# Graph attention with 16 heads on one core: combine steps two pairs later, six pairs compared ahead of an evacuation, TensorE's loop over heads written out

## The chip, the core and the metric

The kernel runs on one NeuronCore of a Trainium2 chip. The metric is the device time of one execution in microseconds (us), the median of several runs. Five engines work in parallel, each through its own list of instructions, and wait for each other on semaphores: PE (TensorE, matmuls; PEld is its loading of weights), DVE (VectorE), ACT (ScalarE), POOL (GpSimd) and SP (SyncE, here only a queue that issues DMAs).

## What is computed

A layer of graph attention over 4096 nodes with 16 heads of 64 columns, with a residual and a layer norm around it. The reference, cut to what matters (N = 4096, D_IN = 1024, H = 16, DH = 64, ALPHA = 0.2, MASK_VAL = -65500):

```python
seq = (x @ W_seq).reshape(N, H, DH)
score1 = jnp.einsum('nhd,d->hn', seq, a1)
score2 = jnp.einsum('nhd,d->hn', seq, a2)
scores = score1[:, :, None] + score2[:, None, :]
scores = jax.nn.leaky_relu(scores, negative_slope=ALPHA)
scores = scores + (1.0 - adj)[None, :, :] * MASK_VAL
attn = jax.nn.softmax(scores, axis=-1)
hidden = jnp.einsum('hij,jhd->ihd', attn, seq).reshape(N, D_IN)
hidden = jax.nn.elu(hidden @ W_out + b_out)
x = _layernorm(x + hidden, axis=-1)
```

`adj` is a random 0/1 matrix of 4096 x 4096.

## The kernel before

It has three stages. The first makes `seq`, the scores and a transposed 8-bit copy `adjT` of the adjacency that stays in SBUF. The last multiplies by `W_out` and does the residual and the norm. The change is in the middle one, the attention.

The exponential of a leaky ReLU of a sum splits into products: where the score is positive it is one product of a row factor and a column factor, where it is negative another. So no exponential is taken per element. Each element needs only a sign: for a block of 128 columns j and 1024 rows i the kernel compares the two scores, masks the result with the adjacency, and gets two 0/1-like matrices in fp8, `state` (positive) and `neg` (negative). PE multiplies both by the prepared values `rhs` and adds up in PSUM.

The work is cut into 64 **parts**: 16 heads (H) times NB = 4 groups of 1024 rows. A part has NQ = 16 **pairs** q of column blocks. For each pair:

- ACT compares both blocks of an even pair, and the first of an odd pair (`compare`, L511); DVE compares the other block of an odd pair (L716).
- DVE makes `state` of the pair with one instruction ("pos", `make_pos`, L729) and then `neg` (`make_neg`, L744).
- PE runs 32 matmuls (`mm`, L962): 8 row blocks x 2 column blocks, for `state` and for `neg`.

`state` and `neg` are rings of RING = 8 pairs: pair q may be compared when PE has used pair q - 8, which it tells by `neg_used` and, for the last two pairs of a part, by `bank_ready`.

All 8 PSUM banks hold one part. At a part's end PE does pairs 14 and 15 for the first four banks, tells `bank_ready`, then for the other four. ACT empties each half into `ev` (`evacuate`, L536) and tells `bank_free`, which PE's next part waits for, half by half. DVE then does eight **combine** steps on `ev` (L756, L760, L765, L769, L772, L776, L781, L784): add high and low halves, scale, add both branches, divide, and split into two f16 parts. They stand between the mask instructions of the next part, by a fixed list in `beside`. When the last is done, SP stores the two parts of the hidden rows to DRAM (`store_hidden`); `evacuate` waits for the stores of the part before.

The order on the engines is written out by hand:

- ACT: `late` pairs 4 to 15 of part g, `early` pairs 0 to 3 of part g + 1, then `evacuate(g)`. A loop over heads with four parts written out in its body, offset by one part.
- DVE: `step` does pairs 3 (AHEAD) to 15 of part g and pairs 0 to 2 of part g + 1, with the combine steps of part g - 1 between them. Behind pair q's `pos` comes the compare of pair q + 1 if that is odd, then the `neg` of pair q - 1, then the combine step listed for q. The same kind of loop.
- PE: an outer loop `hp` over pairs of heads; in its body two inner loops `b` over four parts, one for each of two buffers (`par`) of `rhs`.
- POOL: while head h is worked on it makes the `rhs` of the next head in four chunks, L404 to L416, one for each part; a chunk waits for a load that SP issues behind the part's last compare. PE waits for each chunk (`rhs_made`).
- SP, in this order for each part: `next_row` (wait for all compares of part g, load the row of scores of part g + 2), the load of POOL's next chunk, `store_hidden(g)`.

A wait written `wait_alone` stands on its own with a count on a spare semaphore; `wait_ge` alone does not.

The functions that the change touches, with the line numbers of the profile:

Of the kernel before, what the change touches and what calls it, by code (L numbers as in the profile page):

```python
# [35 lines left out]
N, D, H = 4096, 1024, 16  # L36
# [5 lines left out]
BLK = 8  # L42
BN = BLK * P
NB = N // BN
G = H * NB
NQ = NT // 2
# [9 lines left out]
AHEAD = 3  # L56
RING = 8
SIDE = BLK // 2


def released(q):
# [8 lines left out]
def build(nc, x, adj, w_seq, a1, a2, w_out, b_out, out):  # L70
# [17 lines left out]
    with ctx:  # L88
# [37 lines left out]
        state = sb("state", [P, RING, 2, BN], U8, ph3)  # L126
        neg = sb("neg", [P, RING, 2, BN], U8, ph3)
# [69 lines left out]
        s = type("Sems", (), {n: sem(n) for n in names})  # L197
# [11 lines left out]
        def wait_alone(eng, name, semaphore, value):  # L209
            eng.wait_ge(semaphore, value)  # L210
            eng.sem_inc(tally[name], 1)
# [231 lines left out]
        def _(act):  # L443
# [70 lines left out]
            def pairs(g, head, slot_row, qs):  # L514
                for q in qs:
                    if q == 0:
                        act.wait_ge(s1row_loaded[slot_row], row_loads(g, slot_row))
                    if q >= RING:
                        wait_alone(act, "act", s.neg_used, (NQ - 3) * g + released(q - RING))
                    elif not (isinstance(g, int) and g == 0):  # L520
                        was = q - RING + NQ
                        if was < NQ - 2:
                            wait_alone(act, "act", s.neg_used, (NQ - 3) * (g - 1) + released(was))
                        else:
                            wait_alone(act, "act", s.bank_ready, 2 * g)
                    compare(slot_row, head, 2 * q, q % RING, 0)
                    if q % 2 == 0:
                        compare(slot_row, head, 2 * q + 1, q % RING, 1)
# [14 lines left out]
            act.wait_ge(s.expin_made, 4)  # L543
            nc.scalar.activation(rowA, rowA, ACT.Exp).then_inc(s.exp_made, 1)
            nc.scalar.activation(rowC, rowC, ACT.Exp).then_inc(s.exp_made, 1)
            early, late = range(4), range(4, NQ)
            pairs(0, 0, 0, late)
            pairs(1, 0, 1, early)
            evacuate(0)
            with act.Fori(0, H - 1) as hd:  # L550
                for b in range(1, NB + 1):
                    g, n = hd * NB + b, b + 1
                    head, part = hd + b // NB, b % NB
# [27 lines left out]
        def _(dve):  # L581
# [101 lines left out]
            for br in range(2):  # L683
                n = 1 + 3 * br
# [65 lines left out]
            def combine(step, g, head, part):  # L750
                at = 6 * g
                rows = bass.ds(part * BLK, BLK)
                hl = ev.rearrange("p k b c -> p (k b) c")
                if step == 0:
                    dve.wait_ge(s.bank_free, 2 * (g + 2))
                    nc.vector.tensor_tensor(hl[:, :, 0:V1], hl[:, :, 0:V1], hl[:, :, V1:V2], ALU.add)\  # L756
                        .then_inc(s.mix_step, 1)
                elif step == 1:
                    dve.wait_ge(s.mix_step, at + 1)
                    nc.vector.tensor_tensor(ev[:, :, :, 0:V1], ev[:, :, :, 0:V1],  # L760
                                            row2[:, :, head, rows].rearrange("p b k -> p k b").unsqueeze(3)
                                            .to_broadcast([P, BLK, 2, V1]), ALU.mult).then_inc(s.mix_step, 1)
                elif step == 2:
                    dve.wait_ge(s.mix_step, at + 2)
                    nc.vector.tensor_tensor(ev[:, :, 0, 0:V1], ev[:, :, 0, 0:V1], ev[:, :, 1, 0:V1], ALU.add)\  # L765
                        .then_inc(s.mix_step, 1)
                elif step == 3:
                    dve.wait_ge(s.mix_step, at + 3)
                    nc.vector.reciprocal(den[:, 0, :], ev[:, :, 0, DH]).then_inc(s.mix_step, 1)  # L769
                elif step == 4:  # L770
                    dve.wait_ge(s.mix_step, at + 4)
                    nc.vector.tensor_scalar(den[:, 1, :], den[:, 0, :], amax[:, bass.ds(head, 1)], H_SCALE,  # L772
                                            ALU.mult, ALU.mult).then_inc(s.den_step, 1)
                elif step == 5:
                    dve.wait_ge(s.den_step, 4 + g)
                    nc.vector.tensor_tensor(ev[:, :, 0, 0:DH], ev[:, :, 0, 0:DH],  # L776
                                            den[:, 1, :].unsqueeze(2).to_broadcast([P, BLK, DH]), ALU.mult)\
                        .then_inc(s.mix_step, 1)
                elif step == 6:
                    dve.wait_ge(s.mix_step, at + 5)  # L780
                    nc.vector.tensor_copy(hid_part[0], ev[:, :, 0, 0:DH]).then_inc(s.mix_step, 1)  # L781
                elif step == 7:
                    dve.wait_ge(s.mix_step, at + 6)
                    nc.vector.tensor_tensor(hid_part[1], ev[:, :, 0, 0:DH], hid_part[0], ALU.subtract)\  # L784
                        .then_inc(s.hout_made, 1)


            def beside(q, done):

                if done is not None:  # L790
                    if AHEAD <= q < AHEAD + 3:
                        combine(q - AHEAD, *done)
                    elif q == AHEAD + 3:
                        combine(3, *done)
                        combine(4, *done)
                    elif AHEAD + 3 < q <= AHEAD + 6:
                        combine(q - AHEAD + 1, *done)

            def masks(pairs, done=None):
                if pairs[0][-1] % 2 == 1:  # L800
# [18 lines left out]
            with dve.Fori(0, H - 2) as hd:  # L819
                for b in range(1, NB + 1):  # L820
                    g, n, m = hd * NB + b, b + 1, b - 1
                    step(g, hd + b // NB, b % NB, b % 2, (hd + n // NB, n % NB, n % 2),
                         (g - 1, hd, m))
            for g in range(G - 2 * NB + 1, G):
                head, b = g // NB, g % NB
# [53 lines left out]
        def _(pe):  # L879
# [81 lines left out]
            def mm(k, m, sl, jj, par, j, br, start, stop):  # L961
                return nc.tensor.matmul(ps[:, k, br * V2:(br + 1) * V2],  # L962
                                        m[:, sl, jj, k * P:(k + 1) * P].bitcast(F8),
                                        rhs[:, par, j, br, :], start=start, stop=stop,
                                        skip_group_check=True)


            def chunk_made(hp, par, c):
                wait_alone(pe, "pe", s.rhs_made, NB * (2 * hp + par) + c + 1)

            def whole_pairs(q0, h, par, start, stop):

                for k in range(h * SIDE, (h + 1) * SIDE):
                    for br, m in enumerate((state, neg)):
                        for q in (q0, q0 + 1):
                            for jj in range(2):
                                last = mm(k, m, q % RING, jj, par, 2 * q + jj, br,
                                          start and br == 0 and q == q0 and jj == 0,
                                          stop and br == 1 and q > q0 and jj == 1)
                return last  # L980

            pe.wait_ge(s.first_made, 2)
            with pe.Fori(0, H // 2) as hp:
                for par in range(2):
                    with pe.Fori(0, NB) as b:
                        g = (2 * hp + par) * NB + b

                        chunk_made(hp, par, 0)
                        wait_alone(pe, "pe", s.neg_made, NQ * g + 2)
                        for h in range(2):  # L990
                            wait_alone(pe, "pe", s.bank_free, 2 * g + h + 1)
                            last = whole_pairs(0, h, par, True, False)
                        last.then_inc(s.neg_used, 1)
                        for q in range(2, NQ - 2):
                            sl = q % RING
                            if q % (NQ // NB) == 0:
                                chunk_made(hp, par, q * NB // NQ)
                            wait_alone(pe, "pe", s.pos_made, NQ * g + q + 1)
                            for jj in range(2):
                                for k in range(BLK):  # L1000
                                    last = mm(k, state, sl, jj, par, 2 * q + jj, 0, False, False)
                            wait_alone(pe, "pe", s.neg_made, NQ * g + q + 1)
                            for jj in range(2):
                                for k in range(BLK):
                                    last = mm(k, neg, sl, jj, par, 2 * q + jj, 1, False, False)
                            last.then_inc(s.neg_used, 1)

                        wait_alone(pe, "pe", s.neg_made, NQ * (g + 1))
                        for h in range(2):
                            last = whole_pairs(NQ - 2, h, par, False, True)  # L1010
                            last.then_inc(s.bank_ready, 1)

            def output_tile(t, r, u):
                pe.wait_ge(hT_loaded[u], 2 * (r + 1) * DMA)
# [34 lines left out]
```

## Time and profile before

| what | value |
|---|---|
| median of 3 runs | 2844.15 us (2842.79 to 2850.01) |
| profiled execution | 2854.74 us |
| its span, first to last instruction | 2853.0 us |
| mean granted TensorE clock | 0.986 |
| PE busy | 94% |
| DVE busy | 84% |
| ACT busy | 74% |
| POOL busy | 22% |

The profile is one execution. Its times count from the first instruction. An engine's busy time counts its instructions on data, not its waits and branches; a busy PE is not PE at its peak. The attention stage runs from about 495 us to 2504 us of the span; its first part (part 0) ends at about 533 us. In lists of waits "issue" means that the engine waited for nothing that the profile shows.

### The profile page before, as it was taken

How to read it: one execution, taken by the hardware profiler on the slowest of the kernel's cores; microseconds unless marked ns; L12 is line 12 of the kernel's file. 1: busy time of each engine (PE TensorE's matmuls, PEld its weight loads, DVE VectorE, ACT ScalarE, POOL GpSimd, SP SyncE). 2: the span in 40 equal slices, each digit the busy share in tenths (PEclk: the TensorE clock that was granted, in tenths of full speed). 3: DMA queues.
4: the chain of work that ended last, by engine and by line, in shares of the span. 5: the costliest groups of instructions: out<-in, count | busy, mean ns of one | idle time of the engine just before them, and what ended most of it. 6: DMA issues, size and time to landing. Idle time of an engine off the chain costs nothing.

```text
span 2853.0 us, 95878 instructions
## 1 busy us (share of the span) xinstructions
PE 2668.8 (94%) x37132; PEld 2267.8 (79%) x37132; DVE 2406.3 (84%) x3964; ACT 2105.8 (74%) x2030; POOL 636.5 (22%) x689
## 2 busy tenths in 40 slices
PE   6999997999999999999999999999999999999998
PEld 3555554999999999999999989999998999944443
DVE  6878768999889989998998899899889988856666
ACT  5666555788798888888898888889888888912222
POOL 1422001522222223223222322232223221000000
PEclk9999998999999999999999999999999999999999
DMA  7766663111111111111111111111111110165554
GB/s 220 191 180 173 147 145 102 27 30 35 43 30 31 44 32 30 35 43 30 31 34 43 30 31 35 42 31 31 35 41 31 35 42 24 37 171 153 154 154 125
DMA packets 319615, 205.36 MB, mean 72 GB/s; under 512 B 280848, under 2 KB 281360, under 8 KB 315280
## 3 DMA queue, kind: packets, MB, share of 16 engines
q1 hardware_dynamic: 298512, 127.21, 18.2%
q0 software_dynamic: 7040, 41.95, 7.3%
q10 hardware_dynamic: 13824, 33.56, 3.0%
q8 instruction: 84, 1.38, 0.2%
q14 instruction: 155, 1.27, 0.1%
HBM read 164.13 MB, written 55.31 MB: 77 GB/s over the span
## 4 chain that ended last, share of the span: by engine, by line
PE 62%; issue 20%; DVE 11%; DMA 3%; ACT 2%; SPq 1%; DVEq 1%; POOL 0%; ACTq 0%; POOLq 0%
PE ps L962 52%; DVE state L716 3%; PE ps L896 3%; PE ps L897 3%; PE ps L898 3%; DVE ev L760 2%; DMA adj_in<-in_adj 2%; DVE ev L765 1%; DVE state L729 1%; DVE neg L744 1%; PE ps L909 1%; ACT state L511 1%; DMA adjT<-in_L_gnn_W_seq 1%; DVE prod L614 1%; DVE xT_lo L598 1%
## 5 line engine op out<-in xcount | busy, mean ns | idle before, releaser
L511 ACT ACTIVATE state<-s1row,s 128x1024 int8<-128x1024 f32 x1536 | 1607.0, 1136 | 54.5 <-PE ps L962 27.3
L962 PE MATMUL ps<-rhs,neg 128*128 128x130 f16 x16384 | 1228.5, 220 | 80.9 <-DVE neg L744 79.2
L962 PE MATMUL ps<-rhs,state 128*128 128x130 f16 x16384 | 1227.7, 220 | 40.7 <-issue 25.8
L962 PEld LDWEIGHTS ps<-rhs,neg 128*128 128x128 fp8e4 x16384 | 1005.8, 98 | 99.4 <-issue 98.7
L962 PEld LDWEIGHTS ps<-rhs,state 128*128 128x128 fp8e4 x16384 | 1008.2, 98 | 47.7 <-issue 42.3
L729 DVE SCALAR_TENSOR_TENSOR state<-state,adjT 128x512 uint32<-128x512 uint32 x1024 | 744.3, 727 | 44.8 <-ACT state L511 36.4
L744 DVE TENSOR_SCALAR neg<-state 128x1024 uint16<-128x1024 uint16 x1024 | 458.3, 453 | 0.0
L716 DVE TENSOR_SCALAR state<-s1row,s 128x1024 uint8<-128x1024 f32 x512 | 404.9, 791 | 34.0 <-issue 34.0
L536 ACT ACTIVATE ev<-ps 128x1040 f32<-128x1040 f32 x128 | 132.9, 1038 | 231.6 <-PE ps L962 231.6
L404 POOL TENSOR_TENSOR vcol<-col,ginv 128x16 f32<-128x16 f32 x60 | 15.4, 257 | 1284.3 <-DMA col<-col_d 946.2
L756 DVE TENSOR_TENSOR ev<-ev 128x1040 f32<-128x1040 f32 x64 | 117.4, 1834 | 119.0 <-ACT ev L536 119.0
L896 PE MATMUL ps<-w_hi,xT_hi 128*128 128x512 f16 x512 | 197.3, 385 | 20.0 <-DVE xT_lo L598 17.4
L896 PE MATMUL ps<-o_w,hT_hi 128*128 128x512 f16 x512 | 195.2, 381 | 5.0 <-DMA hT_lo<-hid_d 5.0
L897 PE MATMUL ps<-w_lo,xT_hi 128*128 128x512 f16 x512 | 196.7, 384 | 0.0
L898 PE MATMUL ps<-w_hi,xT_lo 128*128 128x512 f16 x512 | 196.4, 384 | 0.0
L897 PE MATMUL ps<-o_w,hT_hi 128*128 128x512 f16 x512 | 195.1, 381 | 0.0
L898 PE MATMUL ps<-o_w,hT_lo 128*128 128x512 f16 x512 | 195.1, 381 | 0.0
L567 ACT ACTIVATE ebuf<-ebuf 128x512 f32<-128x512 f32 x64 | 40.3, 630 | 170.3 <-DVE ebuf L845 170.3
L416 POOL TENSOR_TENSOR rhs<-vbuf,rhs 128x520 f16<-128x520 f32 x120 | 159.6, 1330 | 21.6 <-POOL rhs L414 21.6
L409 POOL TENSOR_TENSOR vbuf<-stage,vcol 128x512 f32<-128x512 f32 x120 | 159.5, 1329 | 21.4 <-POOL rhs L416 10.7
L447 ACT ACTIVATE adj_in<-adj_in 128x4096 bf16<-128x4096 bf16 x32 | 115.7, 3617 | 46.5 <-DMA adj_in<-in_adj 46.5
L457 ACT ACTIVATE adjT<-ps 128x1024 bf16 (+1 forms) x96 | 98.4, 1026 | 48.0 <-PE ps L909 36.1
(91 smaller groups left out, 1857.7 us busy)
## 6 DMA issues: line engine op xcount, KB each, us to landing
adj_in<-in_adj POOLq DMA_DIRECT2D x32, 1024.0 KB, 9.3
s1row<-s_d SPq DMA_DIRECT2D x63, 512.0 KB, 4.1
xin<-in_x SPq DMA_DIRECT2D x32, 512.0 KB, 8.9
seq_d<-seq_o ACTq DMA_DIRECT2D x64, 256.0 KB, 3.9
hid_d<-ev SPq DMA_DIRECT2D x128, 128.0 KB, 2.7
xres<-in_x SPq DMA_DIRECT2D x32, 512.0 KB, 4.8
out<-ybuf ACTq DMA_DIRECT2D x32, 512.0 KB, 4.8
stage<-seq_d SPq DMA_DIRECT2D x60, 256.0 KB, 3.9
```

What stands on the lines that cost most here:

```text
L409: nc.gpsimd.tensor_tensor(vbuf[:, :, 0:DH], stage[:, :, :], vcol[:, :, br:br + 1].to_broadcast([P, CT, DH]), ALU.mult)\
L416: last = nc.gpsimd.tensor_tensor(rhs[:, par, ts, br, V1:V2], vbuf[:, :, :], rhs[:, par, ts, br, 0:V1], ALU.subtract)
L511: nc.scalar.activation(state[:, slot, jj, :].bitcast(I8), s1row[:, slot_row, :], ACT.Sign, scale=-1.0, bias=ns2[:, head, j:j + 1]).then_in ...
L536: nc.scalar.activation(ev[:, ks, :, :].rearrange("p k b c -> p k (b c)"), ps[:, ks, 0:2 * V2], ACT.Copy).then_inc(s.bank_free, 1)
L716: nc.vector.tensor_scalar(state[:, q % RING, 1, :], s1row[:, row, :], ns2[:, head, 2 * q + 1:2 * q + 2], MASK_ONE, ALU.is_gt, ALU.mult).th ...
L729: nc.vector.scalar_tensor_tensor(out=both, in0=both, scalar=SIGN4, in1=adj_pair(part, q), op0=ALU.bitwise_xor, op1=ALU.bitwise_and)\
L744: nc.vector.tensor_scalar(neg[:, q % RING, :, :].bitcast(U16), state[:, q % RING, :, :].bitcast(U16), SIGN2, 1, ALU.bitwise_and, ALU.logic ...
L756: nc.vector.tensor_tensor(hl[:, :, 0:V1], hl[:, :, 0:V1], hl[:, :, V1:V2], ALU.add)\
L896: nc.tensor.matmul(proj_ps[bank], hi, r_hi[:, k, cs], start=(k == 0), stop=False)
L897: nc.tensor.matmul(proj_ps[bank], hi, r_lo[:, k, cs], start=False, stop=False)
L898: last = nc.tensor.matmul(proj_ps[bank], lo, r_hi[:, k, cs], start=False, stop=(k == KT - 1))
L962: return nc.tensor.matmul(ps[:, k, br * V2:(br + 1) * V2], m[:, sl, jj, k * P:(k + 1) * P].bitcast(F8), rhs[:, par, j, br, :], start=start ...
```

## The change

Three edits.

1. DVE: the list in `beside` starts the combine steps at pair 5 of the step instead of pair 3; their order and number stay.
2. ACT: `early` has six pairs (0 to 5) instead of four, `late` starts at pair 6. The first part's own pairs are still all compared before.
3. PE: the outer loop over pairs of heads is written out in the program, 16 times; the inner loop over the four parts of a head stays a loop. The waits for `rhs_made` are now plain waits for constants.

GpSimd's program and SP's are as before.

```diff
+EARLY = 6
...
-            early, late = range(4), range(4, NQ)
-            pairs(0, 0, 0, late)
+            early, late = range(EARLY), range(EARLY, NQ)
+            pairs(0, 0, 0, range(4, NQ))
             pairs(1, 0, 1, early)
             evacuate(0)
...
             def beside(q, done):
                 if done is not None:
-                    if AHEAD <= q < AHEAD + 3:
-                        combine(q - AHEAD, *done)
-                    elif q == AHEAD + 3:
-                        combine(3, *done)
-                        combine(4, *done)
-                    elif AHEAD + 3 < q <= AHEAD + 6:
-                        combine(q - AHEAD + 1, *done)
+                    for n in {5: [0], 6: [1], 7: [2], 8: [3, 4], 9: [5], 10: [6], 11: [7]}.get(q, []):
+                        combine(n, *done)
...
-            def chunk_made(hp, par, c):
-                wait_alone(pe, "pe", s.rhs_made, NB * (2 * hp + par) + c + 1)
...
-            with pe.Fori(0, H // 2) as hp:
-                for par in range(2):
-                    with pe.Fori(0, NB) as b:
-                        g = (2 * hp + par) * NB + b
-                        chunk_made(hp, par, 0)
-                        wait_alone(pe, "pe", s.neg_made, NQ * g + 2)
+            for head in range(H):
+                par = head % 2
+                with pe.Fori(0, NB) as b:
+                    g = head * NB + b
+                    pe.wait_ge(s.rhs_made, NB * head + 1)
+                    wait_alone(pe, "pe", s.neg_made, NQ * g + 2)
...
-                            if q % (NQ // NB) == 0:
-                                chunk_made(hp, par, q * NB // NQ)
+                        if q % (NQ // NB) == 0:
+                            pe.wait_ge(s.rhs_made, NB * head + q * NB // NQ + 1)
```

The rest of PE's part is the same text one level less deep.

## Rows read from the trace of the kernel before

**Rows 1.** Page, busy time of each engine over the span.
```profile
PE 2668.8 (94%) x37132; PEld 2267.8 (79%) x37132; DVE 2406.3 (84%) x3964; ACT 2105.8 (74%) x2030; POOL 636.5 (22%) x689
```

**Rows 2.** Windows: stage, a DVE step, one at a head's start, two quiet ones.
```profile
core 0: us, PE busy (x) PEld busy (x) DVE busy (x) ACT busy (x) POOL busy (x), PEclk, DMA share, GB/s
533.00:2504.20 1971.20, 1866.83 (x32257) 1842.26 (x32256) 1772.69 (x3015) 1700.96 (x1633) 489.51 (x527) 0.99 0.15 36
...
560.49:591.22 30.73, 29.41 (x515) 29.02 (x513) 27.70 (x50) 27.02 (x26) 8.59 (x9) 1.00 0.15 36
...
621.99:656.83 34.84, 32.17 (x561) 31.67 (x559) 29.92 (x49) 28.22 (x28) 10.61 (x13) 1.00 0.15 33
...
2442.86:2472.01 29.15, 29.15 (x515) 29.01 (x513) 25.46 (x49) 27.02 (x26) 0.00 (x0) 1.00 0.06 9
```

**Rows 3.** Waits in the stage: for whom, us in total, times, longest.
```profile
PE ps L962 <- DVE neg L744: 76.9, 104, 1.6
PE ps L962 <- issue: 25.8, 7, 3.9
...
DVE ev L756 <- ACT ev L536: 111.2, 55, 4.7
DVE state L729 <- ACT state L511: 36.4, 37, 2.9
DVE state L716 <- issue: 34.0, 13, 2.8
...
ACT state L511 <- issue: 26.9, 14, 2.1
```

**Rows 4.** Timeline of PE: start, us, engine line, count, idle before and its releaser.
```profile
562.96 0.22 PE L962 MATMUL ps<-rhs,state 128*128 128x130 f16 x1
...
570.22 1.07 PE L962 MATMUL ps<-rhs,state 128*128 128x130 f16 x16
572.38 1.07 PE L962 MATMUL ps<-rhs,neg 128*128 128x130 f16 x16 [1.09 <-DVE neg L744]
...
624.18 0.39 PE L962 MATMUL ps<-rhs,neg 128*128 128x130 f16 x4
624.51 0.39 PE L962 MATMUL ps<-rhs,state 128*128 128x130 f16 x4
...
749.57 0.39 PE L962 MATMUL ps<-rhs,neg 128*128 128x130 f16 x4
753.66 0.59 PE L962 MATMUL ps<-rhs,state 128*128 128x130 f16 x4 [3.70 <-issue]
...
2416.52 0.39 PE L962 MATMUL ps<-rhs,state 128*128 128x130 f16 x4
...
2424.68 1.07 PE L962 MATMUL ps<-rhs,neg 128*128 128x130 f16 x16
```

**Rows 5.** Windows behind two of PE's stops, columns as in rows 2.
```profile
753.60:756.50 2.90, 2.84 (x27) 2.87 (x28) 2.90 (x4) 2.90 (x4) 2.54 (x3) 0.50 0.00 0
...
1005.10:1009.20 4.10, 4.08 (x44) 4.10 (x45) 4.10 (x4) 3.77 (x4) 3.74 (x4) 0.58 0.02 4
```

**Rows 6.** Timeline of DVE: a normal part, a head's start, a quiet part.
```profile
574.03 0.41 DVE L744 TENSOR_SCALAR neg<-state 128x1024 uint16<-128x1024 uint16 x1
...
625.68 2.04 DVE L756 TENSOR_TENSOR ev<-ev 128x1040 f32<-128x1040 f32 x1 [2.13 <-ACT ev L536]
...
636.96 0.41 DVE L744 TENSOR_SCALAR neg<-state 128x1024 uint16<-128x1024 uint16 x1
...
2417.67 1.24 DVE L756 TENSOR_TENSOR ev<-ev 128x1040 f32<-128x1040 f32 x1 [2.48 <-ACT ev L536]
...
2425.32 0.42 DVE L744 TENSOR_SCALAR neg<-state 128x1024 uint16<-128x1024 uint16 x1
```

**Rows 7.** Timeline of ACT: the evacuation of the first half, quiet part.
```profile
2444.00 1.04 ACT L536 ACTIVATE ev<-ps 128x1040 f32<-128x1040 f32 x1 [1.41 <-PE ps L962]
```

**Rows 8.** Timeline of SP: stores of a hidden part, load of a row.
```profile
580.04 1.02 SPq L273 DMA_DIRECT2D hid_d<-ev  x2
...
586.47 0.37 SPq L258 DMA_DIRECT2D s1row<-s_d  x1
```

More of the change, by code:

```diff
@@ L982, in _ @@
             pe.wait_ge(s.first_made, 2)
-            with pe.Fori(0, H // 2) as hp:
-                for par in range(2):
-                    with pe.Fori(0, NB) as b:
-                        g = (2 * hp + par) * NB + b
-                        chunk_made(hp, par, 0)
-                        wait_alone(pe, "pe", s.neg_made, NQ * g + 2)
-                        for h in range(2):
-                            wait_alone(pe, "pe", s.bank_free, 2 * g + h + 1)
-                            last = whole_pairs(0, h, par, True, False)
-                        last.then_inc(s.neg_used, 1)
-                        for q in range(2, NQ - 2):
-                            sl = q % RING
-                            if q % (NQ // NB) == 0:
-                                chunk_made(hp, par, q * NB // NQ)
[L998 to L1011, printed above, removed]
@@ new lines, in _ @@
+            for head in range(H):
[4 more added lines that the diff above has]
+                    wait_alone(pe, "pe", s.neg_made, NQ * g + 2)
+                    for h in range(2):
+                        wait_alone(pe, "pe", s.bank_free, 2 * g + h + 1)
+                        last = whole_pairs(0, h, par, True, False)
+                    last.then_inc(s.neg_used, 1)
+                    for q in range(2, NQ - 2):
+                        sl = q % RING
+                        if q % (NQ // NB) == 0:
+                            pe.wait_ge(s.rhs_made, NB * head + q * NB // NQ + 1)
+                        wait_alone(pe, "pe", s.pos_made, NQ * g + q + 1)
+                        for jj in range(2):
+                            for k in range(BLK):
+                                last = mm(k, state, sl, jj, par, 2 * q + jj, 0, False, False)
+                        wait_alone(pe, "pe", s.neg_made, NQ * g + q + 1)
+                        for jj in range(2):
+                            for k in range(BLK):
+                                last = mm(k, neg, sl, jj, par, 2 * q + jj, 1, False, False)
+                        last.then_inc(s.neg_used, 1)
+                    wait_alone(pe, "pe", s.neg_made, NQ * (g + 1))
+                    for h in range(2):
+                        last = whole_pairs(NQ - 2, h, par, False, True)
+                        last.then_inc(s.bank_ready, 1)
```

## The prediction, made before the change was run

> **What bounds the kernel now.** I read the page's busy shares first, then the attention stage by itself (63 of its 64 parts, from 533.0 us to 2504.2 us), then who waits for whom there, then single parts in the timelines. Over the whole run PE is busy 94%, DVE 84%, ACT 74% [rows 1]: three engines close enough together that a share decides nothing. The stage is two thirds of the span [rows 2], and it is all that the change touches.
>
> What would it last if PE never waited? The last three parts answer that: there GpSimd has no more values to make, DVE and ACT have left their loops, and PE has no idle time at all. A part there takes 29.15 us [rows 2]. 63 x 29.15 = 1836 us, against 1971: 135 us are lost in the stage, and they are the pot. The waits name most of it [rows 3]: 76.9 us for `neg` from DVE (104 times), and 25.8 us "issue" (7 times). A listed wait is smaller than its loss: the batch due at 571.13 (0.91 after 570.22) began at 572.38, a loss of 1.25 for 1.09 listed [rows 4]. With 0.2 us more for each of 104 waits, `neg` is 98 us. The 7 issue idles stand where the outer loop on PE, two heads a turn, jumps back: PE gets four more matmuls at 749.57 and the next at 753.66 [rows 4], and behind the stop the granted clock is 0.50 for 2.9 us, behind another 0.58 for 4.1 us [rows 5], that is 1.2 GHz instead of 2.4 for most of the time. That costs (1-0.50) x 2.9 = 1.5 us and (1-0.58) x 4.1 = 1.7 us more. Together 3.7 + 0.2 + 1.5 = 5.4 us each, 38 us for seven. 98 + 38 = 136: the pot is explained.
>
> Why does `neg` come late, by a little, once a part? In a quiet part (start 2416.52) PE wants the `neg` of pair 5 one batch pair after that of pair 4 (2424.68), so at 2426.49; DVE finished it at 2425.74 [rows 4, 6]: 0.75 us to spare. In a part with GpSimd at work the same `neg` is finished 574.44 - 562.96 = 11.5 us after the part's start, not 9.2; where a head begins 637.37 - 624.51 = 12.9 us. DVE is slowed by 2.3 and 3.6 us, more than it has to spare. The reason is in the busy time of a DVE step: 25.45 us quiet, 27.70 with GpSimd, 29.92 at a head's start, for the same instructions [rows 2].
>
> **The change, part by part.**
> *Combines two pairs later, six pairs compared ahead.* No instruction is added or removed; 8 combine instructions and 3 ACT compares per part change places. The last part's order is telling: evacuation, combine 0, pos, compare, neg, combine 1, and so on. After the change DVE does the same sequence, but with pairs 6, 7, 8 where 4, 5, 6 stood, because pairs 4 and 5 are compared ahead of the evacuation, and DVE does them while it now waits for the evacuation. So every `neg` behind the combines is ready at the same distance from the part's start, but PE wants it two pairs later. A pair is (2424.68 - 2416.52) / 4.5 = 1.81 us of PE, so 0.75 to spare becomes 0.75 + 3.63 = 4.4 us. That covers 2.3 and, by 0.7, also 3.6. Gain of this step: up to 98 us, less what part 0 and starts of heads keep.
>
> What hides the moved work: DVE's wait for the evacuation, 2.48 us in a quiet part [rows 6], takes two pos, one compare and two neg, 0.6 + 0.6 + 0.7 + 0.3 + 0.3 = 2.5 us by the distances between their starts. If that cover is gone (DVE arrives late), combine 0 is late by as much and the 4.4 us shrink. On ACT the three compares cost 3 x 1.04 = 3.1 us before the evacuation and save the same behind it; ACT's 1.41 us of idle in a quiet part [rows 7] stay. But pairs 4 and 5 may only be compared when PE has used pairs 12 and 13 of the part before: the last compare can start 1.81 us before the first half is ready and lasts 1.04, so it hides with 0.8 to spare. Nothing else is queued behind it on ACT but the evacuation, for which PE and DVE would wait.
>
> Combine 7 moves from beside pair 9 to beside pair 11, some 2.5 us. Behind it on SP stand the two stores of the hidden part (580.04) and then the next row's load (586.47) [rows 8]: 6.4 us lie between them, so the load stays where it is. The next evacuation waits for the stores; they are issued 17 us into a part of 30.7, so 20 us still leave it 9.
>
> *PE's loop written out.* It removes the seven jumps back; from any head to the next PE now falls through. The trace of before has that too, between the two heads of a turn: from 624.18 to 624.51 PE passes from one head's loop to the next with a step of 0.33 [rows 4], 0.1 more than inside a part. So 38 us go. The jumps within a head stay; none of them shows an idle. The wait for GpSimd's values loses its separate count, which I take as 0: in this stage the view lists nothing for PE but the two waits above.
>
> The Trainium skill, Runtime: NRT & Kernel Launch, "Instruction fetch mechanics", says that a taken jump out of the two pages held stalls on a fetch. The seven idles agree; by that rule the 48 jumps inside the heads, over a body of 512 matmuls and as many weight loads, would stall too, before and after alike, and the pot would be larger by 259 us. The trace lists no such idle, so the measurement decides: 0 here.
>
> **What ends last then.** DVE's own need: 1971.2 - 111.2 - 36.4 (its waits for ACT) = 1824 us [rows 2, 3], its 34.0 us of loop stalls included. That is only 12 us under PE's 1836. And the idle time that it now fills lies mostly beside GpSimd: busy time above quiet is 1772.7 - 63 x 25.45 = 169 us, over 489.5 us of GpSimd less about 134 of DVE's idle, 0.48 us per us. Filling the 134 costs up to 64 more: 1888. So the stage takes between 1836 (PE ends last) and 1888 (DVE ends last); the pair of them is so even that I take the middle, 1862, a gain of 109 us. The ACT loop stall (26.9 us in 14 [rows 3], 2 us each) lies inside the 4.4 us of margin. The profiled execution took 2854.74 us (span 2853.0), 10.6 above the median 2844.15; taken off the median: 2844 - 109 = 2735.
>
> **The rivals.**
> *A, contention follows.* If GpSimd came to cost DVE in every part what it does at a head's start, 29.92 - 25.45 = 4.5 us, DVE needs 1824 - 169 + 60 x 4.5 = 1925 us: gain 46, 2798. For it: DVE would now work in nearly all of GpSimd's time. Against: a head's start is the dearest step in the trace. The Trainium skill, SBUF — State Buffer, "Who interferes with whom", speaks of one shared port pair with an exclusive lock, the loser blocked for the whole instruction; that is this rival's mechanism, and combine 0, 1.24 us in a quiet part and 2.04 at a head's start [rows 6], agrees with it.
> *B, fetch at each new head.* The written-out heads are each first visits; if all 15 passages stalled like the seven: 2735 + 15 x 5.4 = 2816, less what DVE catches up meanwhile. Against: the passages at 624.5 and seven like it stall nothing.
> *C, slower.* Bodies at 16 places instead of 2: if the jumps inside a head (3 a head, 48) began to stall, 48 x 5.4 = 259 us: 2735 + 259 = 2994. It decides from 109 / 5.4 = 20 jumps on. Against: neither of the two places stalls now.
> *D, ACT late.* If the compares of pairs 4 and 5 wait longer than the 0.8 us, PE waits for freed banks, by up to one compare, 63 x 1.04 = 66: 2801; a whole 1.7 us a part would eat everything.
> *E, it does not do what it says.* The `neg` waits only move to pairs 6 to 8 and keep their size; the loop's 38 remain: 2806.
>
> **How the numbers follow.** Forecast 0.65 (its own range 2709, PE's floor, to 2761, DVE's ceiling); A 0.13, B 0.06, C 0.05, D 0.05, E 0.06. 2705 (the floor less 4 for the spread of runs) to 2800 holds the forecast, most of A and part of B, D and E: some 0.8. A measurement here tells 0.3%, 9 us. Slower is C, 0.05; within 0.3% half of D, 0.03; faster the rest, 0.92.
>
> **What would show it.** Right: no issue idle on PE; `neg` waits under 25 us outside part 0; DVE's wait for the evacuation falls from 111 us to under 60 while its busy time rises above 1773; parts near 29.5 us. Wrong: waits of PE for ACT (D), for issue at 15 or 48 places (B, C), or DVE idle as before with `neg` waits at pairs 6 to 8 (E). The prediction fails most likely by DVE's need, which nothing in the trace of before fixes better than 1824 to 1925.

## The result, and the profile after

The changed kernel takes 2769.76 us (median of 4 runs, 2767.28 to 2776.45), against 2847.08 us for the kernel before (4 runs): ratio 0.9733, 95% interval 0.9708 to 0.9757, faster by 77 us. The forecast was 2735, faster by 109; the time lies inside the range of 2705 to 2800, but above the forecast's own range of 2709 to 2761.

The two profiled executions differ by more, 2854.74 and 2767.28. 11.7 us of that lie ahead of the change: the first matmul of the attention stage starts at 483.1 us instead of 494.8, though no edit touches the first stage. Within the stage, parts 1 to 63 go from 1971.2 us [rows 2] to 1896.0 us: 75 us, which agrees with the medians.

First the page's busy shares of the changed kernel, which answer to [rows 1]. DVE gains five points, PE two.

```profile
PE 2654.8 (96%) x37132; PEld 2254.5 (82%) x37132; DVE 2466.2 (89%) x3964; ACT 2121.5 (77%) x2030; POOL 648.5 (23%) x689
```

Then its windows, with the columns of [rows 2]: the stage from part 1 on, and one normal step of DVE.

```profile
521.10:2417.10 1896.00, 1859.22 (x32257) 1832.24 (x32253) 1832.48 (x3014) 1713.07 (x1629) 501.34 (x528) 1.00 0.16 37
...
577.37:607.19 29.82, 29.43 (x515) 29.08 (x513) 29.66 (x49) 27.36 (x26) 8.55 (x9) 1.00 0.17 36
```

The normal step is the thing to look at: DVE is busy 29.66 of 29.82 us. It has no idle time left, and PE, which needs 29.15, follows DVE's pace. Before, the same step took 30.73 with DVE busy 27.70 [rows 2]: DVE was not full then, it was late at one place. Now it is full. DVE's busy time in the whole stage rose from 1772.7 to 1832.5 us for the same instructions.

The waits in the same stretch, for PE, DVE and ACT, answer to [rows 3].

```profile
PE ps L958 <- DVE neg L745: 34.7, 128, 1.3
...
DVE state L717 <- issue: 33.6, 13, 2.7
DVE state L730 <- ACT state L512: 5.4, 8, 0.9
DVE ev L757 <- ACT ev L537: 4.7, 3, 1.6
...
ACT state L512 <- PE ps L958: 61.3, 163, 0.7
ACT state L512 <- issue: 26.8, 14, 2.2
```

PE's issue idles are gone. DVE's wait for the evacuation fell from 111.2 to 4.7 us. ACT now waits 163 times for PE to free a place in the ring, so ACT is as far ahead as it may be. DVE's waits for others come to 10.1 us, apart from its 33.6 us of loop stalls. PE's waits for `neg`, with 0.2 us more for each of 128, are 34.7 + 25.6 = 60 us, and that is 1896 - 1836, the whole rest of the pot.

Last, ACT's evacuations of the first half of a part, two in a row across a place where the loops of DVE and ACT jump back:

```profile
637.02 1.04 ACT L537 ACTIVATE ev<-ps 128x1040 f32<-128x1040 f32 x1 [0.61 <-PE ps L958]
...
668.34 1.04 ACT L537 ACTIVATE ev<-ps 128x1040 f32<-128x1040 f32 x1 [0.61 <-PE ps L958]
```

A normal part takes 29.8 us, this one 31.3. Where the new contention went is seen by DVE's lines over the whole run (mean ns of one in the last number before the bar), before and then after:

```profile
L729 DVE SCALAR_TENSOR_TENSOR state<-state,adjT 128x512 uint32<-128x512 uint32 x1024 | 744.3, 727 | 44.8 <-ACT state L511 36.4 <-DVE rhs L692 0.3
...
L756 DVE TENSOR_TENSOR ev<-ev 128x1040 f32<-128x1040 f32 x64 | 117.4, 1834 | 119.0 <-ACT ev L536 119.0
```

```profile
L730 DVE SCALAR_TENSOR_TENSOR state<-state,adjT 128x512 uint32<-128x512 uint32 x1024 | 835.3, 821 | 13.2 <-ACT state L512 5.4 <-DVE rhs L693 0.3
...
L757 DVE TENSOR_TENSOR ev<-ev 128x1040 f32<-128x1040 f32 x64 | 89.2, 1393 | 14.9 <-ACT ev L537 14.9
```

The first combine step moved out of GpSimd's time (1.83 to 1.39 us, 28 us in all), the pos instructions moved into it (0.73 to 0.82, 91 us). Laid over each other, the instructions of DVE and of GpSimd coincide for 375.0 us of the stage before and for 477.2 us after; the time in which GpSimd worked and DVE was idle fell from 114.5 to 24.1 us.

### The profile page after: what moved, and what is told of

Read it like the earlier page. It is cut to its first block, busy times and chain, and to the rows that moved or that the text cites. A ratio compares the mean times of both kernels' runs of the same rounds, so it can differ in the third digit from the quotient of the medians.

```text
span 2765.5 us, 95405 instructions
## 1 busy us (share of the span) xinstructions
PE 2654.8 (96%) x37132; PEld 2254.5 (82%) x37132; DVE 2466.2 (89%) x3964; ACT 2121.5 (77%) x2030; POOL 648.5 (23%) x689
## 3 DMA queue, kind: packets, MB, share of 16 engines
q14 instruction: 155, 1.27, 0.2%
## 4 chain that ended last, share of the span: by engine, by line
issue 38%; DVE 35%; PE 20%; DVEq 3%; DMA 2%; ACT 1%; SPq 1%; POOL 0%; POOLq 0%; ACTq 0%
DVE state L717 12%; PE ps L958 12%; DVE state L730 9%; DVE neg L745 5%; PE ps L892 2%; PE ps L894 2%; PE ps L893 2%; DVE ev L757 2%; DVE ev L766 1%; DVE ev L777 1%; DVE ev L785 1%; DVEq L744 1%; PE ps L905 1%; DVE prod L615 1%; DMA adj_in<-in_adj 1%
## 5 line engine op out<-in xcount | busy, mean ns | idle before, releaser
L958 PE MATMUL ps<-rhs,neg 128*128 128x130 f16 x16384 | 1221.9, 220 | 29.8 <-DVE neg L745 28.0
L730 DVE SCALAR_TENSOR_TENSOR state<-state,adjT 128x512 uint32<-128x512 uint32 x1024 | 835.3, 821 | 13.2 <-ACT state L512 5.4
L745 DVE TENSOR_SCALAR neg<-state 128x1024 uint16<-128x1024 uint16 x1024 | 481.5, 475 | 0.0
L717 DVE TENSOR_SCALAR state<-s1row,s 128x1024 uint8<-128x1024 f32 x512 | 428.8, 838 | 33.6 <-issue 33.6
L417 POOL TENSOR_TENSOR rhs<-vbuf,rhs 128x520 f16<-128x520 f32 x120 | 168.4, 1403 | 21.6 <-POOL rhs L415 21.6
L410 POOL TENSOR_TENSOR vbuf<-stage,vcol 128x512 f32<-128x512 f32 x120 | 149.4, 1245 | 21.4 <-POOL rhs L417 10.7
L415 POOL CAST rhs<-vbuf 128x520 f16<-128x520 f32 x120 | 113.2, 943 | 20.5 <-POOL vbuf L413 20.5
```

The source lines that it names most:

```text
L410: nc.gpsimd.tensor_tensor(vbuf[:, :, 0:DH], stage[:, :, :], vcol[:, :, br:br + 1].to_broadcast([P, CT, DH]), ALU.mult)\
L417: last = nc.gpsimd.tensor_tensor(rhs[:, par, ts, br, V1:V2], vbuf[:, :, :], rhs[:, par, ts, br, 0:V1], ALU.subtract)
L717: nc.vector.tensor_scalar(state[:, q % RING, 1, :], s1row[:, row, :], ns2[:, head, 2 * q + 1:2 * q + 2], MASK_ONE, ALU.is_gt, ALU.mult).th ...
L730: nc.vector.scalar_tensor_tensor(out=both, in0=both, scalar=SIGN4, in1=adj_pair(part, q), op0=ALU.bitwise_xor, op1=ALU.bitwise_and)\
L745: nc.vector.tensor_scalar(neg[:, q % RING, :, :].bitcast(U16), state[:, q % RING, :, :].bitcast(U16), SIGN2, 1, ALU.bitwise_and, ALU.logic ...
L958: return nc.tensor.matmul(ps[:, k, br * V2:(br + 1) * V2], m[:, sl, jj, k * P:(k + 1) * P].bitcast(F8), rhs[:, par, j, br, :], start=start ...
```

## The experiments

The theory to test, called theory 1 in the expectations: after the change DVE ends last, with its 33.6 us of loop stalls and with what GpSimd costs it, and what PE saves by its written-out loop is filled by DVE anyway. Each kernel was timed against the kernel before on the same chip; ratios are to that.

**PE's loop alone.** The kernel before with edit 3 only:

```diff
-            with pe.Fori(0, H // 2) as hp:
-                for par in range(2):
+            for head in range(H):
+                par = head % 2
```

> PE's loop over heads written out; the combines and the compares ahead stay as before. Theory 1 (DVE's need sets the end; a stop of PE is time in which DVE catches up): before, eight parts with one stop took 1005.1 - 753.7 = 251.5 us, and two heads without a stop would take 2 x 125.3 = 250.6, so the seven stops are worth about 1 us each: 2840. Rival (each stop lies on the path with its 5.4 us): 7 x 5.4 = 38 us less, 2809.

Measured: 2838.03 us, 0.9969 (0.9955 to 0.9983), 9 us faster. The seven idles are gone from PE's waits, and the waits for `neg` grew from 76.9 to 105.9 us: the time was given back almost at once. Theory 1 holds, the rival's 38 us do not.

```profile
PE ps L962 <- DVE neg L744: 105.9, 120, 1.8
```

**The order alone.** Edits 1 and 2, with PE's loop as before:

```diff
-            for head in range(H):
-                par = head % 2
+            with pe.Fori(0, H // 2) as hp:
+                for par in range(2):
```

> The combines from pair 5 and six pairs compared ahead; PE's outer loop stays a loop with its seven jumps back. Theory 1: DVE fills the stops, 2770 to 2777, nearly the whole gain, with seven issue idles of 3.7 us still on PE. Rival: 38 us worse than the changed kernel, 2808.

Measured: 2771.93 us, 0.9740 (0.9717 to 0.9762). The changed kernel has 0.9733 (0.9708 to 0.9757): no difference. All of the gain that can be measured comes from the order of DVE and ACT. PE's seven stops are still there, 3.6 to 4.1 us each, 26.6 us in all. The list has them under `neg`, because DVE finishes the `neg` of later pairs while PE stands still; those of the first two pairs, which PE's next part starts with, were done before. The list's line for the stage, and one of the stops:

```profile
PE ps L958 <- DVE neg L745: 42.1, 62, 4.1
...
731.58 0.59 PE L958 MATMUL ps<-rhs,state 128*128 128x130 f16 x4 [3.77 <-DVE neg L745]
```

The other 55 waits are 15.5 us. With 0.2 us more for each that is 26.5 us, against 60 in the changed kernel: 34 us less, nearly the 38 that seven stops were put at. So in this kernel PE's stops cost nothing, because DVE uses them to get ahead.

**Half of the order.** The changed kernel with the combines back at pair 3, and the changed kernel with four pairs compared ahead:

```diff
-                    for n in {5: [0], 6: [1], 7: [2], 8: [3, 4], 9: [5], 10: [6], 11: [7]}.get(q, []):
-                        combine(n, *done)
+                    if AHEAD <= q < AHEAD + 3:
+                        combine(q - AHEAD, *done)
...
-EARLY = 6
+EARLY = 4
```

> The changed kernel with the combines back at pair 3: six pairs compared ahead and the loop written out. Theory 1: DVE still stops for the evacuation at pair 3 with pairs 4 and 5 unmade, so it keeps its 2 us of idle a part and loses only the 0.8 us wait for ACT: 2790 to 2810. Rival (the compares ahead are what counts): within 10 us of 2770.

> The changed kernel with four pairs compared ahead: combines from pair 5 and the loop written out. Theory 1: DVE now waits for ACT's compare of pair 4, which comes behind the evacuation, instead of for the evacuation, 3 us of idle a part: 2790 to 2830. Rival (the place of the combines is what counts): within 10 us of 2770.

Measured: 2828.2 us for the first, 0.9939 (0.9920 to 0.9959); 2851.98 us for the second, 1.0021 (1.0007 to 1.0034), slower than before. Both missed the numbers of theory 1 as well as the rival's. Both kernels have PE's loop written out, so each half of the order is to be held against the kernel with that loop alone, 2838.03 us: 10 us faster, and 14 us slower. The reason is in DVE's waits in the stage, first with the combines at pair 3:

```profile
DVE ev L757 <- ACT ev L537: 110.1, 50, 3.7
```

then with four pairs compared ahead:

```profile
DVE state L730 <- ACT state L512: 196.0, 62, 5.4
```

With the combines at pair 3, DVE still waits for the evacuation as long as before (111.2 us). Its wait for ACT's compares is gone, but in the kernel with PE's loop alone that was 22.3 us in all, not the 0.8 us in every part that theory 1 took for it. About half of that comes back as longer instructions beside GpSimd: DVE is busy for 2428.1 us of the run instead of 2417.5. With the combines at pair 5 and four pairs ahead, DVE has nothing to do for some 3 us in each part, as pairs 4 and 5 are compared only behind the evacuation. Neither edit is worth much; the two together are worth 75 us (the order alone), since each supplies what the other needs.

**GpSimd's work left out.** GpSimd makes no values for heads 2 to 15, and PE uses those of heads 0 and 1 again, so this part of the computation is left out; loads, waits and counts stay. In the changed kernel, and in the kernel before:

```diff
-                        chunk((2 * hp + par) * NB + b, 2 * hp + par, b, par)
+                        c = (2 * hp + par) * NB + b
+                        wait_alone(pool, "pool", s.rhs_made, c)
+                        wait_alone(pool, "pool", s.stage_loaded, (c - NB + 1) * 2 * DMA)
+                        nc.gpsimd.sem_inc(s.rhs_made, 1)
```

> The changed kernel; GpSimd makes no values for heads 2 to 15 (PE uses those of heads 0 and 1 again, so this part of the computation is left out); all loads, waits and counts stay. Theory 1 (DVE's need, GpSimd's share in it, sets the end): DVE needs 63 x 25.8 + 34 = 1661 us, PE 1836 ends last, some 55 us less: 2715, parts of 29.15 us and hardly a wait of PE for neg. Rival (the order of DVE and ACT, or the ring, sets the part at 29.8): 2765 to 2770.

> The kernel before, with the same work of GpSimd left out. Theory 1: the waits for neg shrink to the starts behind the loops of DVE and ACT, the seven stops of PE stay in full since DVE is ahead: 2847 - 135 + 38 + 15 to 25 = 2765 to 2775, no better than the changed kernel with that work. Rival (GpSimd is not what makes neg late): within 15 us of 2847.

Measured: 2706.8 us, 0.9508 (0.9484 to 0.9532), and 2769.52 us, 0.9736 (0.9711 to 0.9761). The second is where theory 1 had it, the first 8 us below; both are far from the rivals. The windows of the changed kernel without that work show PE busy in 1831.8 of 1832.4 us, and DVE with 1613.9 us of busy time instead of 1832.5:

```profile
523.90:2356.30 1832.40, 1831.76 (x32256) 1829.53 (x32253) 1613.88 (x3014) 1704.72 (x1629) 23.49 (x23) 1.00 0.16 38
```

So GpSimd costs DVE 219 us in the changed kernel, and without them PE ends last, although DVE's loop still jumps back. In the kernel before, the same omission leaves PE's issue idles whole and takes most waits for `neg`:

```profile
PE ps L965 <- issue: 26.7, 7, 4.0
PE ps L965 <- DVE neg L747: 14.9, 34, 1.3
```

**The loops of DVE and ACT written out**, then DVE's alone, in the changed kernel:

```diff
-            with dve.Fori(0, H - 2) as hd:
+            for hd in range(H - 2):
...
-            with act.Fori(0, H - 1) as hd:
+            for hd in range(H - 1):
```

> The changed kernel with the loops over heads of DVE and ACT written out as well. Theory 1: DVE's 33.6 us of issue idle go and, DVE ending last, the time with them, as far as PE's floor lets it: 30 to 35 us less, 2735 to 2740. Rival (the loop stalls lie in slack, as the prediction had it, or a longer program stalls on fetches elsewhere): 2765 to 2775.

> The changed kernel with only DVE's loop over heads written out; ACT keeps its loop and its 26.8 us of issue idle. Theory 1: ACT is ahead up to the ring, so this is within 5 us of both loops written out. Rival (ACT's stalls reach PE through the evacuation or DVE): 10 us or more above it.

Measured: 2744.41 us, 0.9644 (0.9622 to 0.9665), and 2739.15 us, 0.9631 (0.9605 to 0.9657). The first is 4 us above what theory 1 had. Of the 33.6 us that DVE's loop stalls last, 25 to 31 us come back in the time, so they were on the path; ACT's are worth nothing here. With DVE's loop alone written out, 0.2 us of its issue idle are left:

```profile
DVE state L730 <- issue: 0.2, 1, 0.2
```

**One compare moved from DVE to ACT.** With both loops written out, the second compare of pair 13 is made by ACT in every part:

```diff
+MOVED = 13
+CA = 3 * NQ // 2 + 1
+CD = NQ // 2 - 1
...
-                    if q % 2 == 0:
+                    if q % 2 == 0 or q == MOVED:
                         compare(slot_row, head, 2 * q + 1, q % RING, 1)
...
-                dve.wait_ge(s.cmp_act, 3 * NQ // 2 * g + 3 * (q // 2) + 2 + q % 2)
+                dve.wait_ge(s.cmp_act, CA * g + 3 * (q // 2) + 2 + q % 2 + (q >= MOVED))
```

> Both loops of DVE and ACT written out, and the second compare of pair 13 moved from DVE to ACT in every part (25 compares on ACT, 7 on DVE). Theory 1: with the loops out a part still takes 29.7 us by DVE; the compare is 0.7 us of DVE's need, so PE ends last at 29.15 us a part: 63 x 0.55 = 35 us less than 2740, 2705 to 2710. Rival (ACT, now 25 compares of 1.04 and two evacuations, 28.1 us of a part, comes late to the evacuation): 2735 or more.

Measured: 2700.19 us, 0.9502 (0.9480 to 0.9525): 144 us faster than the kernel before, some 70 faster than the changed one, and 5 below what theory 1 had. PE is busy without a gap:

```profile
522.50:2351.60 1829.10, 1829.08 (x32240) 1828.56 (x32238) 1801.84 (x2951) 1758.11 (x1692) 518.57 (x527) 1.00 0.16 38
```

With no gap left, that is PE's floor for this arrangement. Three more kernels test from here. PE's loop over heads put back (the diff of the order alone):

> The kernel with the moved compare and PE's outer loop a loop again, with its seven jumps back. Theory 1: once PE ends last, nothing fills its stops, and they cost their 5.4 us: 30 to 38 us more than with PE's loop written out, 2735 to 2745. Rival (the stops are free, as between the two orders of the combines): within 8 us of it.

Measured: 2742.46 us, 0.9635 (0.9619 to 0.9652). The same stops that cost nothing in the order alone cost 42 us now that PE ends last:

```profile
PE ps L963 <- issue: 26.0, 7, 4.0
```

The moved compare with the loops of DVE and ACT kept:

> The changed kernel with only the compare of pair 13 moved to ACT; the loops of DVE and ACT stay loops. Theory 1: DVE's need falls by 63 x 0.7 = 44 us to 1832 us, level with PE's 1836: 2725 to 2740. Rival (the loop stalls alone keep DVE late): 2755 or more.

Measured: 2738.85 us, 0.9615 (0.9594 to 0.9636): 31 us from the changed kernel by 0.7 us of work a part taken off DVE.

A second compare moved, that of pair 9, against the kernel with one moved (the counts CA and CD follow):

```diff
-MOVED = 13
+MOVED = (9, 13)
```

> As the kernel with the moved compare and both loops written out, with the second compare of pair 9 moved to ACT as well (26 on ACT, 6 on DVE). Theory 1: PE ends last already, and ACT with 26 x 1.04 + 2 x 0.97 = 29.1 us has nothing left: from the same to 20 us slower than with one compare moved. Rival (DVE still ends last): 10 us or more faster than with one.

Measured: 2712.51 us, 0.9528 (0.9512 to 0.9544), 12 us more in the median, with intervals that overlap. ACT's timeline shows the end of its room: it goes from the compares straight into the evacuation, without the idle before it that the changed kernel has, and in every second part into that of the second half as well. Over the run it waits before 40 of its 128 evacuations; with one compare moved, before all 128.

```profile
587.17 27.13 ACT L515 ACTIVATE state<-s1row,s 128x1024 int8<-128x1024 f32 x26
614.20 2.12 ACT L540 ACTIVATE ev<-ps 128x1040 f32<-128x1040 f32 x2
```

## Why the prediction was right, and where it was wrong

**The pot** was right: 135 us lost in the stage against parts of 29.15 us; the kernel with one compare moved runs its parts in 29.04 and has none of it left. What the two terms in it are worth, 98 for `neg` and 38 for the stops, is another matter, as below.

**Combines two pairs later, six pairs ahead.** That the moved work fills DVE's wait for the evacuation was right (111.2 to 4.7 us, forecast under 60); DVE's busy time rose, and the order alone brings the whole gain. The margin was not: "0.75 to spare becomes 0.75 + 3.63 = 4.4 us" holds only while DVE has idle time. It ran full, and PE waited for `neg` 128 times instead of 104, some 110 of them at pairs 7 and 14, for 34.7 us where under 25 was forecast. The waits became short, they did not go. That the two edits need each other followed from the argument, though it was not said; the two half kernels show it. The stores and ACT's evacuation came in time, as forecast: no wait of PE for ACT is listed.

**PE's loop written out** was wrong in size. The step "So 38 us go" took the stops at their own length. The loop alone is worth 9 us, and behind the new order nothing that can be measured (0.9740 and 0.9733). A stop of PE gave DVE 5.4 us to get ahead, and the waits for `neg` were missing afterwards. The prediction added both as if they were independent. The price itself was about right where PE ends last: 42 us for seven stops with the compare moved. The mistake did not move the time, as DVE ended last, and no stop of PE is in DVE's need.

**The loop stalls.** ACT's, said to lie "inside the 4.4 us of margin", cost nothing, as forecast: with DVE's loop written out, it makes no difference whether ACT's is too. What absorbs them is ACT's lead up to the ring, rather than that margin, of which a full DVE keeps nothing. DVE's were counted in DVE's need, which was right: writing its loop out brought 25 to 31 us. A margin catches what comes late once and is made up for later; an engine that is full never makes it up.

**What ends last** is the step that cost most. The two ends were right: PE's floor 1836, and DVE's need, with the idle time filled beside GpSimd, at most 1888. DVE's need came out as 1896.0 - 4.7 - 5.4 = 1886 us, its busy time 60 us higher where up to 64 were allowed. The choice between them was wrong: "the pair of them is so even that I take the middle, 1862". Two needs are not averaged; the larger one ends last, and the upper price of contention was the one to take, since filling DVE's idle was what the change was expected to do. 1896 instead of 1862 is 34 us, the forecast's error (32 us in the medians). That the ceiling itself came so near was in part luck: no row shows the 134 us of DVE's idle beside GpSimd. The traces have 114.5 us, and 102 us more of DVE's work came to lie beside GpSimd, at 60 / 102 = 0.59 us per us instead of 0.48: fewer microseconds at a higher price.

**The rivals.** A's mechanism was in part what happened: contention rose, by 60 us of the 101 that A would have added (1925 - 1824). The Trainium skill, SBUF — State Buffer, "Who interferes with whom", speaks of a port pair that DVE and GpSimd share under an exclusive lock; with GpSimd's instructions gone the pos instruction falls from 821 to 698 ns and the first combine step from 1393 to 1254, which agrees as to who is in the way, while no run here shows the lock itself. B and C did not come: PE lists no issue idle, and no wait longer than 1.3 us, at any of 15 passages or any jump inside the 16 heads. D did not either. Of E the place was right, as nearly half of the waits for `neg` moved to pair 7, but they did not keep their size.

## What to carry to other kernels

When two engines' needs in a stage lie within a few per cent, work out both with the price of the new overlap in them and take the larger; a stop of one engine is worth its length only where the other does not use it to get ahead. Idle time of an engine that shares something with another is not free to fill: part of what is moved in comes back as longer instructions. And two edits that are each worth little or nothing can be worth much together, so an edit tried alone doesn't settle it.

## What the runs showed of the hardware

The price of a loop's jump back differs by engine and by what its body holds: 3.5 to 4.0 us on PE for the outer loop, whose body is the program text of two parts (1024 matmuls and as many weight loads), none for the inner loop over one part's 512 matmuls at any of 16 places, 2.6 us on DVE and 1.9 us on ACT for bodies of four parts. With the loops of DVE and ACT written out, a longer program moved fewer instruction bytes: the page's first instruction queue had 73 packets in both, and the second had 155 (1.27 MB) in the changed kernel, and in the kernel with the compare moved

```profile
q14 instruction: 65, 0.53, 0.1%
```

Beside GpSimd the price was not the same for all of DVE's instructions at all times: a pos took 0.68 us alone and up to 1.67 beside it, and a DVE with nothing to spare paid 219 us for about 500 us of GpSimd's work.
